# Leaving out 48 unread TensorE products from the seventh head pair of an attention block

## What was changed

The helper that issues the unread products and its one call, in slots 9 to 14 of pair 6, are taken out. Nothing else is touched: no other instruction, wait or order of instructions on any engine.

```diff
@@ -1265,12 +1265,6 @@
-            def keep_busy(times):
-
-                e.wait_ge(v_lo, T * PAIRS - 1)
-                for _ in range(times):
-                    e.matmul(banks[:, PROJ, 0:2 * P], identr[:], values[:, 0, 0, :, :], start=True, stop=True)
-
             def project(q, k, part=3):
@@ -1423,8 +1417,6 @@
                     if s >= STREAM_FROM and prepares(gp, 2):
                         done = sum(STREAM[STREAM_FROM:s])
                         stream(gp + 2, done, done + STREAM[s] - (HELD if s == ROW0 else 0))
-                    if gp == PAIRS - 2 and STREAM_FROM <= s < SLOTS - 1:
-                        keep_busy(8)
                     for q, k, part in PLAN.get((gp, s), ()):
                         project(q, k, part)
```

## What the kernel has to compute

```python
def _L1_cond_ref(x, emb, W_emb, b_emb, g_norm, W_qkv, g_q, g_k, W_out):
    scale_shift = emb @ W_emb + b_emb
    scale, shift = jnp.split(scale_shift, 2, axis=-1)
    xn = _rms_norm(x, g_norm) * (1.0 + scale) + shift
    qkv = xn @ W_qkv
    ...
    q = _rms_norm(q, g_q)
    k = _rms_norm(k, g_k)
    logits = jnp.einsum('bhqd,bhkd->bhqk', q, k) * d ** (-0.5)
    attn = jax.nn.softmax(logits, axis=-1)
    o = jnp.einsum('bhqk,bhkd->bhqd', attn, v)
    o = jnp.swapaxes(o, 1, 2).reshape(b, n, dim)
    return o + o @ W_out
x = x + _L0_cond_ref(fside_BxSx1_0, cond_2048[:, None, :], x, 10240)   # 1.0 at the 10240 largest entries
x = x + _L1_cond_ref(x, cond_2048[:, None, :], ...)                    # 16 heads of 64, x is (4, 1024, 1024) f32
```

## Where the time went without the edit

| | |
|---|---|
| median of 3 runs | 695.36 us (694.9 to 696.42) |
| profiled execution, span of the slowest core (core 1) | 706.9 us |
| spans of cores 0, 1, 2, 3 | 704.2, 706.9, 695.6, 696.1 us |
| spans of cores 4, 5, 6, 7 | 691.4, 692.4, 692.0, 692.9 us |
| TensorE busy on core 1 | 667.6 us (94%) |
| VectorE busy | 581.6 us (82%) |
| ScalarE busy | 466.1 us (66%) |
| GpSimd busy | 336.4 us (48%) |
| chain that ended last | TensorE 69%, VectorE 18%, ScalarE 5% |

### Its profile

How to read it: one execution, slowest core, us unless ns; L and a number is a source line. 1 busy time by engine, 2 the same in 40 slices (tenths; PEclk the granted TensorE clock), 3 DMA queues, 4 the chain that set the end, 5 groups by cost and what they waited for, 6 DMA issues and landing times.

```text
span 706.9 us, 11247 instructions; the slowest of 8 cores (691.4 to 706.9 us)
## 1 busy us (share of the span) xinstructions
PE 667.6 (94%) x4011; PEld 553.1 (78%) x4011; DVE 581.6 (82%) x1086; ACT 466.1 (66%) x842; POOL 336.4 (48%) x270
## 2 busy tenths in 40 slices
PE   0899999999999999999999999999999999979897
PEld 0367787878744988889989988988989989867685
DVE  4978888878787986897988898898898888998924
ACT  2956667666488754677777776876867857866431
POOL 1000000000035672976867858858858755579630
PEclk9988888878799999999999999999999999999999
DMA  8991000000002003020030030030030000190003
GB/s 259 288 323 54 1 1 1 1 1 1 1 0 120 2 2 89 1 76 14 1 90 1 1 90 2 0 90 1 1 90 0 2 1 1 36 322 1 1 1 119
DMA packets 30614, 36.91 MB, mean 52 GB/s; under 512 B 1472, under 2 KB 26080, under 8 KB 29280
## 3 DMA queue, kind: packets, MB, share of 16 engines
q1 hardware_dynamic: 30560, 36.20, 16.7%
HBM read 32.00 MB, written 4.19 MB: 51 GB/s over the span
## 4 chain that ended last, share of the span: by engine, by line
PE 69%; DVE 18%; ACT 5%; issue 3%; POOL 2%; DMA 2%; SPq 1%; ACTq 0%; DVEq 0%; POOLq 0%
PE banks L1147 20%; PE banks L1329 12%; PE banks L1103 7%; PE banks L1346 5%; PE banks L1302 5%; DVE prob_sum L884 4%; PE banks L1187 3%; PE banks L1215 3%; PE banks L1217 3%; PE banks L1230 3%; PE banks L1235 2%; DVE half_max L870 2%; DVE raw L847 2%; DMA params<-in_L_cond_g_norm 2%; ACT pair_a L484 2%
## 5 line engine op out<-in xcount | busy, mean ns | idle before, releaser
L370 POOL TENSOR_TENSOR prob_low<-prob,prob_high 128x512 fp32r<-128x512 f32 x128 | 184.8, 1447 | 84.1 <-PE banks L1235 72.7
L346 POOL TENSOR_TENSOR w_low<-w_full,w_high 128x384 fp32r<-128x384 f32 x64 | 72.3, 1136 | 206.0 <-DVE gain L801 184.1
L1147 PE MATMUL banks<-w_high,xl 128*128 128x256 f32 (+1 forms) x512 | 160.1, 313 | 0.0
L1147 PE MATMUL banks<-w_high,xh 128*128 128x256 f32 (+1 forms) x512 | 159.8, 312 | 0.3 <-DVE values L835 0.3
L1147 PE MATMUL banks<-w_low,xh 128*128 128x256 f32 (+1 forms) x512 | 158.6, 310 | 0.0
L510 ACT ACTIVATE prob_high<-banks 128x512 fp32r<-128x512 f32 x128 | 76.7, 600 | 81.7 <-PE banks L1217 80.3
L884 DVE TENSOR_TENSOR prob_sum<-prob_sum,prob 128x512 f32<-128x512 f32 x112 | 121.0, 1080 | 11.1 <-ACT prob L515 10.1
L559 ACT ACTIVATE mask<-keys,tests 128x3328 bf16<-128x3328 f32 (+1 forms) x31 | 88.8, 2864 | 54.4 <-DVE tests L723 54.4
L1147 PEld LDWEIGHTS banks<-w_high,xh 128*128 128x128 f32 x512 | 97.0, 189 | 4.3 <-issue 0.6
L1147 PEld LDWEIGHTS banks<-w_high,xl 128*128 128x128 f32 x512 | 97.0, 190 | 2.3
L1147 PEld LDWEIGHTS banks<-w_low,xh 128*128 128x128 f32 x512 | 96.9, 189 | 2.3
(11 more groups left out here) (193 smaller groups left out, 1220.0 us busy)
## 6 DMA issues: line engine op xcount, KB each, us to landing
w_full<-in_L_cond_W_qkv SPq DMA_DIRECT2D x24, 512.0 KB, 8.1
wemb<-in_L_cond_W_emb SPq DMA_DIRECT2D x1, 8192.0 KB, 31.3
x_full<-in_L_cond_W_out SPq DMA_DIRECT2D x8, 512.0 KB, 9.9
x_own<-in_x SPq DMA_DIRECT2D x4, 512.0 KB, 8.2
x_rest<-in_x SPq DMA_DIRECT2D x4, 512.0 KB, 13.1
x_scr<-x_own SPq DMA_DIRECT2D x1, 2048.0 KB, 6.5
residual<-x_scr SPq DMA_DIRECT2D x1, 2048.0 KB, 18.2
out_x<-residual SPq DMA_DIRECT2D x8, 256.0 KB, 2.2
```

Of the source, the lines that this page charges most:

```text
L370: e.tensor_tensor(prob_low[:, w % 2, :], prob[:, w % 2, :], prob_high[:, w % 3, :].bitcast(F32), ALU.subtract).then_inc(t_lo, 1)
L1147: i = e.matmul(proj(t)[:, a0:3 * P], a[:, k, t * P:(t + 1) * P], b[gp % 2][:, k, a0:3 * P], start=(n == 0), stop=(n == TILE_MM - 1), skip_ ...
```

## On the chip

The kernel needs nearly the same time, 0.36% less.

| | before | after |
|---|---|---|
| runs that the ratio rests on, us | 694.9 to 696.42 | 692.38 to 693.42 |
| ratio after / before | | 0.9964 (95% interval 0.9953 to 0.9975) |
| span of the slowest core in the profiled execution | 706.9 us (a disturbed core) | 691.2 us (core 6) |
| spans of cores 4 to 7 | 691.4, 692.4, 692.0, 692.9 us | 688.2, 689.9, 691.2, 690.6 us |
| mean granted clock of cores 4 to 7 | 0.998, 0.998, 0.998, 0.994 | 0.988, 0.990, 0.989, 0.990 |

The kernel became 0.36% faster, about 2.5 us (1.7 to 3.3), although TensorE's mean clock fell on each of cores 4 to 7. Executions in which the cores of one die ran slow at a lower clock are left out of the medians, ratios and counts of cores in what follows, and so are cores 0 to 3 of the first profile. The same execution whose time is 692.96 us gave the profile after.

A forecast was written before the change was run, and what follows sets the result against it. The chain was taken to run through VectorE to about 612.8 us, then TensorE. Gain between 2.66 - 1.33 = 1.3 us and somewhat under 1.0 (VectorE's slack), taken as 0.8: 695.36 - 0.8 = 694.6 us, range 692.8 to 697.6.

The forecast's parts named there:

- The 32 products of slots 9 to 12 bring nothing themselves: From 600 to about 612.8 us on core 6 the chain runs through VectorE; removing these products beside it brings nothing.
- 2.66 us of unread products leave the path: From 612.9 us on core 6 TensorE carries the chain; two groups of eight unread products, 1.37 and 1.29 us, leave it.
- The stretch at half clock keeps its length: Assumed for TensorE's 1.2 GHz stretch, about 614 to 618 us: same length, with useful products replacing 2.66 us of unread ones.
- The way to the other side: TensorE's clock drops sooner, returns later: some 8 us more at half rate cost 4 us, ending near 697 us; slower, chance 0.25.
- Half clock gives back 1.33 us: In the half-clock stretch, useful products at half rate fill the freed 2.66 us and give back half, leaving 1.3 us gained.
- VectorE's slack limits the gain to 1.0 us or less, hence 0.8: Between 614 and 618 us VectorE has about 1.0 us of slack before its own order binds; gain taken as 0.8 us.

## Afterwards

### Why the prediction was right in its direction and short in its size

The forecast was 694.6 us, 0.8 us faster, with a range of 692.8 to 697.6, and a gain of over 0.2% was given a chance of 0.33, less than no clear change (0.42); measured were about 2.5 us of gain (0.36%), 692.4 to 693.4 us, at the lower edge of that range. The main cause is that sixteen of the 48 unread products lay on the chain of waits. With these sixteen alone left out the kernel took 692.8 us, as with all 48 left out, with the other 32 alone left out 695.66 us, and 695.1 us with none left out.

- **The 32 products of slots 9 to 12 bring nothing themselves: right.** VectorE set the pace there, busy 1.96 to 2.00 us of each 2, with the products and without. With the late sixteen left out, the kernel took 692.8 us whether these 32 stood in it or not. The run that left out only these gained nothing (ratio 1.0008).
- **2.66 us of unread products leave the path: right.** They stood there as groups of 1.37 and 1.29 us, each partly at half clock (in another run a group wholly at half clock took 1.71 us). From the last reduction of VectorE ahead of them to the row-maximum products 5.10 us passed before (612.89 to 617.99 us) and 3.52 after (613.82 to 617.34): 1.6 us of the 2.66 were kept at that point, the rest went to useful products at half rate and waits for VectorE.
- **The stretch at half clock keeps its length: wrong.** It grew from 3.4 us to 13.7 on every core of the profiled execution. TensorE had no product at all between 604 and 606 us on core 6, where the unread ones had stood, and 2.3 us later the granted clock fell. The way to the other side that the prediction named, an earlier fall and a later return, did happen, with 10.3 us more at half clock; but the loss of 4 us at its end did not follow. Of the 13.7 us about 5.5 (608.3 to 613.8) lay where VectorE set the pace. In the rest the kernel paid less than half clock costs TensorE alone. On seven of the eight cores the chain ran through VectorE from about 10 us after the reference point on (a VectorE sum that ended shortly ahead of TensorE's row-maximum work; from 622.6 us on core 6), and TensorE's lateness was made up while it would have waited: it waited 2.14 us for the low part of W_out before and 0.99 us after.
- **Half clock gives back 1.33 us: a real cost, somewhat too high.** With the late sixteen left out and the clock held up by sixteen other products inside an earlier wait of TensorE, one core ran the whole way to the end of the wait for W_out's low part, where both kernels meet, at full clock. It took 40.81 us, counted from the start of that VectorE sum. The one core of the kernel after on which TensorE led as on this one took 41.78 us with 13.7 us at half clock: 0.97 us more. Where the unread products stayed on the chain the cost was larger: in the kernel before with twelve products added far behind this place, one core had 6.8 us at half clock instead of 3.4 and was about 1.4 us later than the others at the meeting point.
- **VectorE's slack limits the gain to 1.0 us or less, hence 0.8: wrong in size.** At the common point, slot 8 of the last pair, where TensorE waits for W_out's low part, the core on which TensorE still led gained 0.88 us (42.66 us from that VectorE sum before, 41.78 after). This is near 0.8, in part by luck: it is 1.85 us gained at full clock less 0.97 for half clock, and not a limit set by VectorE. The other seven cores gained 1.3 us (41.33 after), and the further 0.45 us is a term that the prediction did not have. In the last 6 us ahead of that point two `xl` subtractions of VectorE took 3.40 us together before and 2.30 after on core 6, as GpSimd stood still in the second of them: its next instruction after 648.8 us waited 1.95 us for TensorE. The copy behind them took 1.41 us before and 0.34 after, and the last subtraction 0.69 before and 1.77 after. Why one core in eight did not go this way was not isolated. It is the one whose clock came back soonest, 9.5 us after the sum against 9.6 to 10.8.
- **What the prediction left out: the slowest core had a second stretch at half clock.** It came in the last pair behind the 2.14 us wait for W_out's low part, cost 1.63 us of chain on the core where it was compared, and was there, judged by the mean clock, on about half of the core runs of the kernel before (111 of 216), and on the slowest core in 23 of 27 executions. After the change no core of the profiled execution had it. Its share was measured apart: with twelve unread products placed in that wait, and the 48 of the change kept, the kernel took 694.0 us, ratio 0.9985, 1.0 us less (0.3 to 1.7). With the 1.3 to 1.5 us that most cores without that stretch gain by the change (1.33 on core 6, 691.06 to 689.60 in the means), that makes 2.3 to 2.5 us, the measured gain. Means of core runs, not all taken side by side, say the same: all cores together went from 691.57 us to 689.60, 2.0 us, and the slowest from 693.41 to 691.08, 2.3 us. The second stretch stays away with the shorter wait: over all profiled executions it came on 13 of 23 cores that waited 2.14 us and on none of 29 that waited 1.02 us or less. The wait is not the whole condition, as the other ten of the 23 show, among them one core of the kernel after.

The Trainium skill, page "TensorE: Matmul & The Clock Gate", section Terms, reckons the penalty of a throttled clock as the time at it times the share of pulses withheld. By that the change should have raised the penalty from 3.4 / 2 = 1.7 us to 13.7 / 2 = 6.8 us. The trace agrees on the rate, 0.43 us against 0.23 for a 512-column product, but not on the kernel's time, which fell by 2.5 us: the rule prices TensorE's own work, and here most of the time at half clock was not on the chain.

### What to carry to other kernels

Products that are there only to keep TensorE's clock up belong where the chain of waits runs through another engine; the same group costs nothing there and its full length, at half rate once the clock has fallen anyway, where the chain runs through TensorE. Read the chain slot by slot before pricing the clock: here four times as long at 1.2 GHz went with a faster kernel, while 3.4 us more of it on a core whose TensorE led cost 1.4 us. And where eight cores run the same program, look at the cores apart, since a stretch at half clock that strikes half of them can set the time of nearly every execution (23 of 27 here).

### What the runs showed of the hardware

The granted clock fell while TensorE still had work. On core 6 of the kernel after it was at 1.00 up to 608.3 us, though TensorE had been idle from 604 to 606 and busy 1.55 us of the next two, and it stayed at 0.50 until 621.9 us, though from 614 on TensorE was busy without a gap and regained it only 8 us later.

VectorE's additions and subtractions of 128x512, with two inputs each, took from 0.68 to 1.78 us, by what GpSimd did meanwhile. The timeline of VectorE on core 6 after the change (start us, us, engine, line):

```profile
645.85 1.78 DVE L884 TENSOR_TENSOR prob_sum<-prob_sum,prob 128x512 f32<-128x512 f32 x1
...
652.48 0.68 DVE L884 TENSOR_TENSOR prob_sum<-prob_sum,prob 128x512 f32<-128x512 f32 x1
```

GpSimd's timeline over the same stretch:

```profile
645.34 1.74 POOL L440 TENSOR_TENSOR xl<-x_full,xh 128x512 fp32r<-128x512 f32 x1
647.08 1.70 POOL L370 TENSOR_TENSOR prob_low<-prob,prob_high 128x512 fp32r<-128x512 f32 x1
650.72 1.28 POOL L370 TENSOR_TENSOR prob_low<-prob,prob_high 128x512 fp32r<-128x512 f32 x1 [1.95 <-PE banks L1230]
```

The same addition takes 1.78 us beside GpSimd's work and 0.68 us once GpSimd is idle (from 652.0 on). GpSimd's own instruction takes 1.70 us where both engines have one after the other, and 1.28 us in the last line. That one ran beside a subtraction too, the one that stands in the chain at 650.79 us with 1.77 us: there VectorE bore the whole delay. The Trainium skill, page "SBUF — State Buffer", section "Who interferes with whom", says that a VectorE instruction with two inputs in SBUF contends with a GpSimd instruction that reads SBUF; the trace agrees, with 1.1 us for each addition or subtraction so met. That is how a wait on one engine became speed on another. From the two subtractions at the end of the chain of core 6 to the end of TensorE's wait it is 652.70 - 647.63 = 5.07 us, against 653.11 - 646.95 = 6.16 in the kernel before. Not all of these 1.1 us is gain by this alone, as the core of the same execution on which it did not happen was 0.45 us behind.
